# Attention step order: row-maximum products moved from a fixed "next step" schedule to one that crosses step boundaries

**Trace summary.** One profiled execution on the slowest core, in us unless ns is written; L12 is line 12 of the kernel. 1 busy time (PEld: TensorE's weight loads), 2 busy tenths in 40 slices (PEclk: granted clock), 3 DMA queues, 4 the chain that ended last, 5 costly groups with the idle time before them and its releaser, 6 DMA issues.

```text
span 2885.2 us, 100124 instructions
## 1 busy us (share of the span) xinstructions
PE 2635.9 (91%) x44274; PEld 1558.1 (54%) x44274; DVE 2293.1 (79%) x2559; ACT 1915.1 (66%) x3858; POOL 1455.8 (50%) x361
## 2 busy tenths in 40 slices
PE   5989999899999899999999999985589989999998
PEld 2467763477744677787777777734232222222233
DVE  4689976699956899999999999956278878888421
ACT  2678854688826799899899989922316556566720
POOL 2268870398931599899999989941300000000000
PEclk8799997899998999999999999995759999999999
DMA  3033300322200200200200110010230010000000
GB/s 58 28 76 71 67 3 1 92 57 47 47 1 22 79 4 4 47 4 4 48 4 4 26 25 4 4 42 1 80 117 6 11 28 6 11 6 1 1 1 22
DMA packets 50642, 83.69 MB, mean 29 GB/s; under 512 B 14076, under 2 KB 21247, under 8 KB 50240
## 3 DMA queue, kind: packets, MB, share of 16 engines
q1 hardware_dynamic: 47776, 69.78, 9.9%
q0 software_dynamic: 2464, 7.87, 1.3%
HBM read 55.46 MB, written 20.45 MB: 26 GB/s over the span
## 4 chain that ended last, share of the span: by engine, by line
PE 55%; issue 19%; DVE 19%; DMA 3%; ACT 2%; SPq 1%; POOL 1%; DVEq 0%; ACTq 0%; POOLq 0%
PE bank L1144 16%; DVE scratch L851 12%; PE bank L1275 6%; PE bank L1304 5%; PE bank L1288 5%; PE bank L1158 4%; PE bank L1053 2%; PE bank L1177 2%; PE bank L1394 2%; PE bank L1345 1%; PE bank L1084 1%; PE bank L1156 1%; DVE region L811 1%; DMA stack<-c_row 1%; PE bank L1102 1%
## 5 line engine op out<-in xcount | busy, mean ns | idle before, releaser
L468 POOL TENSOR_TENSOR scratch<-scratch,c_row 128x2048 f32<-128x2048 f32 x288 | 1316.9, 4594 | 137.7 <-ACT state L626 136.6
L851 DVE TENSOR_TENSOR_SCAN scratch<-stack,state,bank 128x512 f32<-128x512 f32 x1152 | 1355.8, 1257 | 38.0 <-PE bank L1144 29.3
L1144 PE MATMUL bank<-scratch,region 128*32 128x128 f32 x27648 | 1096.3, 274 | 38.1 <-issue 32.9
L1144 PEld LDWEIGHTS bank<-scratch,region 128*32 128x32 f32 x27648 | 999.7, 110 | 210.2 <-issue 149.0
L620 ACT ACTIVATE stack<-region,a 128x512 f32<-128x512 f32 x1152 | 819.8, 715 | 97.1 <-DVE scratch L851 79.8
L932 DVE TENSOR_REDUCE max_part<-bank 128x1 f32<-128x512 f32 x768 | 478.3, 683 | 127.7 <-PE bank L1275 127.3
L1144 PE MATMUL bank<-c_row,region 128*32 128x128 f32 x9216 | 547.7, 274 | 1.7 <-issue 1.7
L698 ACT ACTIVATE scratch<-bank 128x1024 f32<-128x1024 f32 x384 | 373.0, 1021 | 230.9 <-PE bank L1304 230.7
L1144 PEld LDWEIGHTS bank<-c_row,region 128*32 128x32 f32 x9216 | 496.0, 110 | 5.0 <-issue 4.9
L602 ACT ACTIVATE scratch<-ident,weights 128x128 f32<-128x128 f32 x1152 | 390.1, 389 | 34.8 <-DVE region L812 17.9
L1158 PE MATMUL bank<-scratch,fold 128*32 128x512 f32 x2304 | 303.6, 596 | 2.5 <-issue 2.5
(11 more groups left out here) (200 smaller groups left out, 2102.1 us busy)
## 6 DMA issues: line engine op xcount, KB each, us to landing
region<-delta_rows SPq DMA_DIRECT2D x144, 256.0 KB, 6.3
delta_rows<-region SPq DMA_DIRECT2D x12, 768.0 KB, 3.4
qk_parts<-scratch SPq DMA_DIRECT2D x12, 384.0 KB
qk_parts<-region SPq DMA_DIRECT2D x12, 384.0 KB
stack<-qk_parts POOLq DMA_DIRECT2D x8, 384.0 KB, 3.8
stack<-scratch SPq DMA_DIRECT2D x12, 128.0 KB, 2.4
region<-qk_parts SPq DMA_DIRECT2D x1, 1536.0 KB, 8.9
stack<-qk_parts SPq DMA_DIRECT2D x4, 384.0 KB, 11.7
```

The source lines that it names most:

```text
L468: pool.tensor_tensor(h_slot[:, x % H_SLOTS], h_slot[:, x % H_SLOTS], cr, ALU.mult).then_inc(s_hc, 1)
L851: dve.tensor_tensor_scan(h_slot[:, x % H_SLOTS, i, :], a_ring[:, i, :], bn(B_BANK + i), state[:, q, g:g + 1], ALU.mult, ALU.add).then_inc( ...
L1144: ins = pe.matmul(bank[ND * nn:ND * nn + ND, B_BANK + i, b * P:(b + 1) * P], dtu[:, j, at:at + ND], b_diag(x // NJ, nn)[:, b * P:(b + 1) * ...
```

**Old kernel.**

- median of 3 runs: 2882.77 us (2874.65 to 2888.8)
- the profiled execution: 2886.98 us, its span 2885.2 us
- mean granted TensorE clock: 0.933
- busy over the span: TensorE 2635.9 us (91%), VectorE 2293.1 (79%), ScalarE 1915.1 (66%), GpSimd 1455.8 (50%)
- first and last score product (L1304): 2146.7 and 2743.7 us after the span's start
- maximum products (L1275): 768, median 380 ns each
- value products (L1288): 1536, 205.0 us busy in all
- reductions (L932): 768, 478.3 us busy, mean 683 ns
- exponentials (L698): 384, 373.0 us busy, mean 1021 ns

**Task.**

```python
q, k, v = (qkv[0], qkv[1], qkv[2])
scale = HEAD_DIM ** (-0.5)          # HEAD_DIM 16, 12 heads, over all 2048 tokens (B 1, N 2048)
attn = jax.nn.softmax(jnp.einsum('bhqd,bhkd->bhqk', q, k) * scale, axis=-1)
x_attn = jnp.einsum('bhqk,bhkd->bhqd', attn, v)
```

**Change tried.** The maximum products of a step are now numbered through: eight of them (0 to 7) are made in the last two tiles of the step two before, the other 56 in tiles 0 to 12 of the step before, four or five a tile. The transpose stands in tile 13. The value products of a step's last tile are made after the next step's first score products. The loops over steps are written out on SyncE, ScalarE, VectorE and TensorE, and the waits for the loads of queries and keys stand at the first maximum product of a step.

```diff
@@ -64,6 +64,10 @@
 SEARCH_BITS, SEARCH_ROUNDS = 5, 6
 V_RING = 5
 MAX_RING = 3
+MAX_FIRST = 8
+MAX_END = 13
+MAX_AT = [5 if kt in (4, 6, 8, 10) else 4 for kt in range(MAX_END)]
+STEPS = NG * NC
 
 
 def part_stack(t, part, group, lo, hi):
@@ -430,9 +434,8 @@
                 sp.wait_ge(f_mxrow, step + 1)
                 for a in range(3):
                     sp.dma_start(q_stack[KR + a:KR + a + 1, q_cols(c, 0, HG * CK)], max_row[:, a, :]).then_inc(f_qrow, 16)
-            for g in range(NG):
-                with sp.Fori(0, NC) as c:
-                    put_maxima(c + g * NC, c)
+            for step in range(STEPS):
+                put_maxima(step, step % NC)
 
             for c in range(NC):
                 sp.wait_ge(s_fin, CK // P * (c + 1))
@@ -697,9 +700,8 @@
                         act.wait_ge(f_pv, step * KT + (kt - 1 + PV0))
                         act.activation(p_slot[:, 2 * (kt % 2) + half], bank[:, 2 * half:2 * half + 2, :],
                                        ACT.Exp).then_inc(f_p, 1)
-            for g in range(NG):
-                with act.Fori(0, NC) as c:
-                    attn_act(c + g * NC)
+            for step in range(STEPS):
+                attn_act(step)
             for f in range(HID // P):
                 for c in range(NC):
                     item = f * NC + c
@@ -926,14 +928,19 @@
                     dve.scalar_tensor_tensor(qk_left[:, ck(c)], bn(item % 8, CH), scale, qk_part[t][:, 0, ck(c)],
                                              ALU.mult, ALU.subtract).then_inc(f_qk_left, 1)
 
-            def max_dve(step):
-                for m in range(HG * 4 * 4):
+            def max_each(step, ms):
+
+                for m in ms:
                     dve.wait_ge(f_mscore, step * (HG * 4 * 4) + (m + 1))
                     dve.tensor_reduce(max_part[:, m // 4, m % 4:m % 4 + 1], bank[:, 5 + m % MAX_RING, :], AX_X, ALU.max).then_inc(f_mred, 1)
+
+            def max_rows(step):
+
                 dve.wait_ge(f_mred, (step + 1) * (HG * 4 * 4))
                 dve.tensor_reduce(max_q[:], max_part[:], AX_X, ALU.max).then_inc(f_mx, 1)
                 dve.wait_ge(f_mxt, step + 1)
-                dve.wait_ge(f_qrow, step * 48)
+                if step:
+                    dve.wait_ge(f_qrow, step * 48)
                 turned = bank[0:HG * 4, 7, 0:P]
                 dve.tensor_scalar(max_row[:, 0, :], turned, -1.0, None, ALU.mult).then_inc(f_max_part, 1)
                 dve.wait_ge(f_max_part, step * 3 + 2)
@@ -943,19 +950,23 @@
                 dve.wait_ge(f_max_part, step * 3 + 4)
                 dve.tensor_tensor(max_row[:, 2, :], max_left, max_row[:, 1, :], ALU.subtract).then_inc(f_mxrow, 1)
 
-            def take_o(step, g, c):
+            def take_o(step):
+
+                g, c = step // NC, step % NC
                 dve.wait_ge(f_pv, (step + 1) * KT + PV0)
-                dve.tensor_scalar(xa[:, g, bass.ds(c * CK, CK)], bank[:, 4, :], 1.0, None, ALU.mult).then_inc(f_attn, 1)
-            max_dve(0)
+                dve.tensor_scalar(xa[:, g, ck(c)], bank[:, 4, :], 1.0, None, ALU.mult).then_inc(f_attn, 1)
+            max_each(0, range(HG * 16))
+            max_rows(0)
+            max_each(1, range(MAX_FIRST))
             for t in range(4):
                 dve.wait_ge(f_qk_store[t], 16 * len(PAIRS))
-            for g in range(NG):
-                with dve.Fori(0, NC - 1) as c:
-                    max_dve(c + (g * NC + 1))
-                    take_o(c + g * NC, g, c)
-                if g < NG - 1:
-                    max_dve((g + 1) * NC)
-                take_o(g * NC + NC - 1, g, NC - 1)
+            for step in range(STEPS):
+                if step + 1 < STEPS:
+                    max_each(step + 1, range(MAX_FIRST, HG * 16))
+                    max_rows(step + 1)
+                if step + 2 < STEPS:
+                    max_each(step + 2, range(MAX_FIRST))
+                take_o(step)
 
             for g in range(NG):
                 dve.wait_ge(f_sums, g + 1)
@@ -1262,16 +1273,23 @@
             for b in range(KT // 2):
                 value_rows(b)
 
-            def max_pe(step, g, c, ms):
-
+            def max_pe(step, ms):
+
+                g, c = step // NC, step % NC
                 for m in ms:
                     head, qt, r = m // 16, m // 4 % 4, m % 4
-                    if m < MAX_RING:
+                    if m == 0 and g:
+                        pe.wait_ge(f_kload[g], 16)
+                        pe.wait_ge(f_qload[c], 16 * g)
+                    elif m == 0:
+                        pe.wait_ge(f_kload[0], 16)
+                        pe.wait_ge(f_qfirst[c], 16)
+                    if m >= MAX_RING:
+                        pe.wait_ge(f_mred, step * 64 + (m + 1 - MAX_RING))
+                    elif step:
                         pe.wait_ge(f_mred, step * 64)
                         if m == 2:
                             pe.wait_ge(f_mxrow, step)
-                    else:
-                        pe.wait_ge(f_mred, step * 64 + (m + 1 - MAX_RING))
                     pe.matmul(bank[:, 5 + m % MAX_RING, :], q_stack[0:KR, q_cols(c, head, P, qt * P)],
                               k_stack[g % 2][0:KR, head, r * CK:(r + 1) * CK], start=True, stop=True).then_inc(f_mscore, 1)
 
@@ -1279,8 +1297,9 @@
                 pe.wait_ge(f_mx, step + 1)
                 pe.transpose(bank[0:HG * 4, 7, 0:P], max_q[:], ident[:]).then_inc(f_mxt, 1)
 
-            def values(step, g, kt):
-
+            def values(step, kt):
+
+                g = step // NC
                 pe.wait_ge(f_p, step * (2 * KT) + (2 * (kt + 1) + P0))
                 if kt == 0:
                     pe.wait_ge(f_attn, step + O0)
@@ -1289,14 +1308,22 @@
                                     start=kt == 0, stop=kt == KT - 1, tile_position=(0, 32 * h), skip_group_check=True)
                 ins.then_inc(f_pv, 1)
 
-            def attn_pe(step, g, c, ahead):
-
+            def attn_pe(step):
+
+                g, c = step // NC, step % NC
+                done = MAX_FIRST
                 for kt in range(KT):
-
-                    ms = list(range(4 * kt + 4, 4 * kt + 8)) if kt < KT - 1 else []
+                    if kt < MAX_END:
+                        target, ms = step + 1, range(done, min(HG * 16, done + MAX_AT[kt]))
+                        done += MAX_AT[kt]
+                    else:
+                        per = MAX_FIRST // (KT - 1 - MAX_END)
+                        target, ms = step + 2, range(per * (kt - MAX_END - 1), per * (kt - MAX_END))
+                        if kt == MAX_END:
+                            ms = range(0)
+                    if target >= STEPS:
+                        ms = range(0)
                     if kt == 0:
-                        if ahead:
-                            max_pe(step + 1, *ahead, range(4))
                         pe.wait_ge(f_qrow, (step + 1) * 48)
                     for half in range(2):
                         pe.wait_ge(f_p, step * (2 * KT) + (2 * kt + half - 1 + P0))
@@ -1304,37 +1331,24 @@
                             ins = pe.matmul(bank[:, h, :], k_stack[g % 2][0:KR + 3, h, kt * P:(kt + 1) * P],
                                             q_stack[0:KR + 3, q_cols(c, h, CK)], start=True, stop=True)
                         ins.then_inc(f_st, 1)
-                        if ahead:
-                            max_pe(step + 1, *ahead, ms[half:half + 1])
-                    if ahead and kt == KT - 1:
+                        max_pe(target, ms[half:half + 1])
+                    if kt:
+                        values(step, kt - 1)
+                    elif step:
+                        values(step - 1, KT - 1)
+                    if kt == MAX_END and step + 1 < STEPS:
                         max_end(step + 1)
-                    if kt:
-                        values(step, g, kt - 1)
-                    if ahead:
-                        max_pe(step + 1, *ahead, ms[2:])
-                values(step, g, KT - 1)
+                    max_pe(target, ms[2:])
             pe.wait_ge(f_k_pad, 2)
-            pe.wait_ge(f_kload[0], 16)
-            pe.wait_ge(f_qfirst[0], 16)
             for b in range(KT // 2):
-                max_pe(0, 0, 0, range(8 * b, 8 * b + 8))
+                max_pe(0, range(8 * b, 8 * b + 8))
                 value_rows(KT // 2 + b)
             pe.wait_ge(f_v_sb, KT)
             max_end(0)
-            for g in range(NG):
-                for c in range(1, NC):
-                    if g:
-                        pe.wait_ge(f_qload[c], 16 * g)
-                    else:
-                        pe.wait_ge(f_qfirst[c], 16)
-                with pe.Fori(0, NC - 1) as c:
-                    attn_pe(c + g * NC, g, c, (g, c + 1))
-                if g < NG - 1:
-                    pe.wait_ge(f_kload[g + 1], 16)
-                    pe.wait_ge(f_qload[0], 16 * (g + 1))
-                    attn_pe(g * NC + NC - 1, g, NC - 1, (g + 1, 0))
-                else:
```

(5 more changed lines are left out.)

**Predicted.** TensorE was taken to set the pace inside a step, with a chain through the maximum rows at each boundary. Eleven boundaries gave 46 us, with the loads 50 in all: 2883 - 50 = 2833 us, range 2815 to 2859.

**Effect.** The edit saved 1.4% of the run time.

| | before | after |
|---|---|---|
| median | 2882.84 us (2874.65 to 2888.8, 4 runs) | 2844.27 us (2833.09 to 2845.01, 4 runs) |
| profiled execution, its span | 2886.98, 2885.2 us | 2845.01, 2843.1 us |

The ratio is 0.9859, with a 95% interval of 0.9825 to 0.9893: 38.6 us less by the medians.

What follows compares the result with a forecast made beforehand.

Steps and rivals of the forecast that it cites:

- The pace inside a step: Inside each step TensorE was taken to set the pace; after the change a step takes about 46.8 us instead of 51.
- The floor of 45.3 us a step: TensorE's least time per step: 128 x 0.22 us of product spacing plus 16 x 1.07 us of value products.
- The boundary: Between steps: last reduction, transpose, small VectorE operations, row transfers and score restart, 5 to 7 us, to be filled with products.
- the sum: 46 us from 11 boundaries between steps, with the wait for loads going too, counted as 50 us saved in all.
- The loads: At a group's start, the wait for all four query chunks, 6.9 us in two places, goes as each is awaited singly.
- The written-out loops, as the way to a slower kernel: Unrolled step loops stall TensorE for instructions, 0.5 us a tile over 192 tiles: 96 us, 2929 us; slower given 0.04.

**Why the prediction held, and where it was off.**

The forecast was 2833 us, with 2815 to 2859 as its range; the time is 2844.27 us. The direction and the range held; the gain was 38.6 us for the 50 forecast.

**What caused the gain.** TensorE no longer stops at the step boundary for the three rows of maxima. In the kernel before, the rows cost it 21.9 us in 11 waits and the loads of queries and keys 6.9 us; all its matmul waits in the attention were 42.5 us and became 13.0, and 43 us at 1.2 GHz became about 1.5. The half clock follows from the idle time: with the loops written out and eight needless products put into each wait for the rows, the clock fell at only two of eleven boundaries, those where TensorE still waited 3.5 and 3.4 us for loads. That the rows' time is the cause was shown directly. In a variant of the changed kernel without products two steps ahead (2858.6 us), moving the transpose from tile 13 to tile 15, and so the rows by two tiles, with no other product moved, took 2958.2 us: the waits for the rows rose from 5.0 to 50.5 us, and about 96 us ran at 1.2 GHz.

**The pace inside a step: right in size, one reason wrong.** The floor of 45.3 us a step came from the spacing of TensorE's products, and 1.5 us were added for tile 13 and for the copy of the output, 46.8 in all. Measured are 47.12, ten times over. The stall at the copy is there: TensorE waits 1.09 us for a bank behind it. But the reason given for it, that the copy is queued behind eight reductions, is not it. VectorE had finished these and waited 1.26 us for the value products of the old step's last tile, which the change moved behind the next step's first scores. With these value products back in their own step, and the eight reductions still ahead of the copy, the stall was gone and the steps took 46.1 us. That 1.5 us came out nearly right was in part luck.

**The boundary: right in what goes, incomplete in what it is made of.** The 5 to 7 us of a boundary were put down to the reduction, the transpose, the rows and the restart. Part of it is TensorE at 1.2 GHz. With the loops written out and nothing else changed, two boundaries with nearly the same wait for the rows gave intervals of 50.30 us (1.62 us of waiting, then 3.4 us at 1.2 GHz) and 49.01 us (1.78 us, no fall of the clock): about 1.45 us for one such fall. The 43 us of the kernel before are then worth some 18 us, an estimate. The mean clock of 0.96 in this stretch was to be seen in the profile before. The page "TensorE: Matmul & The Clock Gate" of the Trainium skill, section "HAM oscillation — how this bites in real kernels", describes waits for transfers between bursts of products, after which each burst starts at the low clock. The trace agrees in part: with the rows two tiles later the first pair behind a wait of 5.12 us took 1.03 us. In the kernel before, a wait of 1.77 us was followed by a first pair of 0.66 us and a slow one of 1.06, and that wait is shorter than those of the page's example. Since the sum took the whole difference between 51 and the pace inside a step, this omission didn't harm it, but a reader who took only the idle time as the prize would have had under two thirds of it.

**The loads: counted twice.** The sum had 46 us for eleven boundaries of 51 us each and came to 50 with the wait for the loads, 6.9 us in two places, of which it took 4 without saying why not all. The 51 us was already the mean of all eleven intervals of the kernel before (51.13), the long one of 57.51 at the second group's start among them; without the two at a group's start the mean is 50.35. So the loads were in the 46, and the attention lost 47.4 us in all. Nor is it enough to wait for each load singly, the reason given: that alone, in the old order, took 2880.9 us beside 2881.0 without it, for at the second group's start the maximum rows, issued together with 1.9 MB of loads, then kept TensorE waiting for 6.96 us. In the changed kernel the rows are issued 4.3 us before these loads, and with the rows two tiles later, and so beside the loads, the wait there was 10.39 us against 5.1 at most other boundaries.

**The written-out loops, as the way to a slower kernel: did not come.** They were put at three engines and are written out on four. Writing them out alone gave a ratio of 0.9985 (0.9966 to 1.0004).

**What the sum left out.** The order of the products changes in three ways, and the prediction priced them as one. Ending the maxima early is the largest: with that and the moved value products but no product two steps ahead the kernel took 2858.6 us (ratio 0.9906). The eight products two steps ahead add some 1.8 us a step. The value products of the last tile, moved behind the next step's scores, cost: put back alone they gave 2830.05 us (ratio 0.98, 0.977 to 0.9829) and steps of 46.1 us in place of 47.12.

**What stays open.** In the profiled executions the attention accounts for 47.4 us, and the work ahead of it took 5.2 us more. The medians differ by 38.6, in an interval of about 31 to 50 us. The rest may be scatter in code that the change doesn't touch, and no run here says how much of it lies in the medians. How the gain splits between idle time and half clock is an estimate: 29.5 us less of waits and some 18 of clock make about 47, but the tiles changed as well, and the needless products in the wait, which took the clock from 0.96 to 0.98, moved the total by only 0.2%, with overlapping intervals. What decides whether the clock falls after a wait of 1.4 to 2 us stays open too.

**What to carry to other kernels.**

Where a short serial chain (a last reduction, a transpose, small operations, a transfer) feeds the next step, end its inputs a few tiles early, and then ask which engine has nothing to do in those tiles: give that one work from the step after. Price a stop of TensorE as idle time and the clock behind it. Time each part of a change that moves several things: here one of three worked against the other two, and it was to be seen as a 1.1 us wait repeated ten times.

**What the runs showed that I had not expected.**

In three kernels with the old order, nineteen waits for the rows of 1.4 to 2.0 us stood at a boundary between steps; fourteen were followed by 3.4 or 6.8 us at 1.2 GHz, five were not. Of six waits of 0.56 to 0.88 us one was. In the kernel whose rows came two tiles later (5.12 us idle at a boundary) the half clock was 96 us in 535, some 9 us a step.

Three row transfers of 4 KB issued by SyncE took a median of 7.4 us when GpSimd's loads of 384 KB and 1536 KB were issued within half a microsecond of them, and 7.3 us in the kernel before at the same place; away from large loads they took 1.8 to 2.2. The page "DMA: Bandwidth & Descriptors" of the Trainium skill says of arbitration that each DMA engine takes its queues in turn, a whole packet at a time. The times fit this, as the small transfers finished ahead of the 1536 KB load (10.4 us), but late; the order of the packets was not looked at here.
